# Weighting of the second mixture's outputs: half of it moved to ScalarE and to adds of whole quarters

## The chip, the cores and the metric

The kernel runs on one core of one Trainium2 chip. The metric is the device time of one execution in microseconds. Three timed runs of the kernel before gave 3606.56, 3611.05 and 3614.27 us, with a median of 3611.05 us. One more execution was recorded by the profiler; it took 3606.04 us, and its trace spans 3604.5 us.

## The reference

`x` holds 8192 nodes of 128 features. Four layers follow one another, each added to `x`: a graph convolution over a dense adjacency of 8192 x 8192, a mixture of eight experts, a graph attention over the same adjacency, and a second mixture of four experts whose router is a small graph attention over 524288 edges. Only the end of the last one matters here:

```python
scores = _layernorm(agg, ln_gamma, ln_beta).reshape(M, HEADS, NUM_EXPERTS).mean(1)
topk_s, topk_i = jax.lax.top_k(scores, TOP_K)          # TOP_K = 2
w = jax.nn.softmax(topk_s, axis=-1)
out = jnp.zeros_like(x)
for ei in range(NUM_EXPERTS):                          # 4
    g = jnp.where(topk_i == ei, w, 0.0).sum(-1)
    hh = jax.nn.gelu(x @ W1[ei] + b1[ei], approximate=False)
    out = out + g[..., None] * (hh @ W2[ei] + b2[ei])
```

Every expert's output for every node is computed, and each is weighted by `g`, which is zero for the two experts that the router didn't choose. `x` plus this sum is the kernel's output.

## The kernel before

The nodes are kept as 64 tiles of 128 (`T` = 64), node on the partition, feature along the free dimension. `resid` (128 partitions x 64 tiles x 128) is the running `x`. A block is four tiles (`SB4` = 4, 512 elements in a partition, `BANK`), so there are 16 blocks, and a quarter is four blocks, or 16 tiles (`TB`).

The outputs of the second mixture's four experts (`E1` = 4) are computed early, while the router's edges are gathered, and don't depend on the gates. Each expert's output for a block is a unit; the 64 units go to the tensor `unit_out` in HBM (`u_d`), 256 KB each. When the last edge group is done they come back, a block at a time, with all four experts side by side, 4 x 512 elements in a partition, 1 MB a block. They go into eight slots (line 393): slots 0 to 3 in the buffer `feat`, and 4 to 7 in the buffer `work`. Quarter 0 uses slots 0 to 3, quarter 1 slots 4 to 7, quarter 2 slots 0 to 3 again, and quarter 3 slots 4 to 7.

VectorE works through the router's end (lines 1447 to 1467) and then `best` (lines 793 to 815), which finds the two best experts of each node; ScalarE gives it one exponential in between (line 2137). The last instruction of `best` writes `gates` (128 x 64 x 8) and is signalled in `gates_ready`. Then comes the weighting, lines 1469 to 1480. For each quarter it waits for the four loads, and then runs, for each of the four experts and each of the 16 tiles, one scalar_tensor_tensor of 128x128: `resid` = slot x gate + `resid`, where the gate is one number per partition. `link` makes VectorE wait for the last of each 16. After the four experts of a quarter, `weighed` goes up by one.

SyncE (queue SP) issues the transfers in the order of its program, lines 566 to 581. It loads quarter 0, waits for `weighed` to be 1 (the router's sums are taken, so `work` is free), loads quarter 1, and then, for each quarter as it is weighed, first stores that quarter of `resid` (1 MB) to the output, and behind it, after quarters 0 and 1, issues the four loads of the quarter after next. The order of the engines' instructions is written by hand; nothing reorders it.

After its exponential at line 2137 ScalarE has no more work.

Of the kernel before, what the change touches and what calls it, by code (L numbers as in the profile page):

```python
# [10 lines left out]
ALU = mybir.AluOpType  # L11
ACT = mybir.ActivationFunctionType
AX = mybir.AxisListType

P = 128
BANK = 512
# [25 lines left out]
def build(nc, d, out):  # L42
# [4 lines left out]
    TB = IB // P  # L47
    E0, H0 = d["W1a"].shape[1], d["W1a"].shape[2]
    E1, H1 = d["W1b"].shape[1], d["W1b"].shape[2]
    C0, C1 = H0 // P, H1 // P  # L50
    SB4 = 4
# [44 lines left out]
    with ExitStack() as c:  # L96
        def sb(n, s, dt=F32):
            return c.enter_context(nc.sbuf_tensor(n, s, dt))

        def sem(n):  # L100
            return c.enter_context(nc.semaphore(n))
# [4 lines left out]
        resid = sb("resid", [P, T, P])  # L106
        feat = sb("feat", [P, T * 130])
        work = sb("work", [P, 18432])
# [23 lines left out]
        gates = sb("gates", [P, T, 8])  # L132
# [86 lines left out]
        featT = feat[:, 0:N]  # L219
# [118 lines left out]
        ln_ready = sem("ln_ready"); sub_ready = sem("sub_ready"); sq_ready = sem("sq_ready"); sq_used = sem("sq_used");  # L338
        tr_ready = sem("tr_ready"); tr_copied = sem("tr_copied")
        lg_ready = sem("lg_ready"); tops_done = sem("tops_done"); exp_ready = sem("exp_ready"); gates_ready = sem("gates_ready")  # L340
        unit_out = [sem("unit_out0"), sem("unit_out1")]; unit_kept = sem("unit_kept"); weighed = sem("weighed")
        h_ready = sem("h_ready"); hid_ready = sem("hid_ready"); y_ready = sem("y_ready");
        hx_ready = sem("hx_ready"); hx_copied = sem("hx_copied"); wext_ready = sem("wext_ready");
        mx_ready = sem("mx_ready"); mxt_ready = sem("mxt_ready"); mxd_ready = sem("mxd_ready"); mxb_ready = sem("mxb_ready")
# [5 lines left out]
        self_in = sem("self_in"); self_exp = sem("self_exp")  # L350
        last_in, LAST0 = edges_in, 16
        pt_in, PT0 = f_in, 16 * FT // FU
        gathered, GA0 = yg_in, 128 * NB
        oh_ready = sem("oh_ready"); ohp_ready = sem("ohp_ready"); oht_ready = sem("oht_ready"); dst_ready = sem("dst_ready")
        z_ready = sem("z_ready"); ez_ready = sem("ez_ready"); vals_ready = sem("vals_ready"); sum_ready = sem("sum_ready")
# [37 lines left out]
        slots = [(featT[:, s * 4 * BANK:(s + 1) * 4 * BANK], f_in[4 + s], 16 * FT // FU) for s in range(4)] + \  # L393
# [353 lines left out]
        def _(dve):  # L747
            link = Chain(dve, dve_c)
            nvar = [0]

            def bc(ap, shape, axis=2):
                return ap.unsqueeze(axis).to_broadcast(shape)
# [262 lines left out]
            for n, b in enumerate(ORD):  # L1015
                ts = slice(b * TB, (b + 1) * TB)
                rs, own = resid[:, ts, :], bc(dinv[:, ts], [P, TB, P])
# [74 lines left out]
            for k in range(NB):  # L1092
# [10 lines left out]
                for t in range(TB):  # L1103
                    g = ORD[k] * TB + t
                    ins = dve.scalar_tensor_tensor(resid[:, g, :], ps[:, kb + t // 4, (t % 4) * P:(t % 4 + 1) * P],
                                                   dinv[:, g:g + 1], resid[:, g, :], ALU.mult, ALU.add)
# [218 lines left out]
            rs = resid[:, (NB - 1) * TB:NB * TB, :]  # L1325
# [143 lines left out]
            for q in range(4):  # L1469
                for b in range(4 * q, 4 * q + 4):  # L1470
                    _, loaded, before = slots[b % 8]
                    dve.wait_ge(loaded, before + 16 * (b // 8 + 1))
                for e in range(E1):
                    for b in range(4 * q, 4 * q + 4):
                        for t in range(SB4):
                            g = b * SB4 + t
                            ins = dve.scalar_tensor_tensor(resid[:, g, :], slots[b % 8][0][:, e * BANK + t * P:e * BANK + (t + 1) * P],  # L1477
                                                           gates[:, g, e:e + 1], resid[:, g, :], ALU.mult, ALU.add)
                    link(ins)
                dve.sem_inc(weighed, 1)  # L1480


# [367 lines left out]
        def _(act):  # L1850
# [284 lines left out]
            root(lst[:, 1, :], nv[0])  # L2135
            act.wait_ge(tops_done, NB + 1)
            act.activation(wts[:, 0, :], wts[:, 0, :], ACT.Exp).then_inc(exp_ready, 1)


_ORDER = ["x", "adj", "adjT", "edge_index", "W0T", "b0", "Wr", "br", "lngb", "W1a", "b1a", "W2a", "b2a",  # L2140
# [45 lines left out]
```

## Time and profile before

| | |
|---|---|
| median of three runs | 3611.05 us |
| lowest and highest | 3606.56, 3614.27 us |
| profiled execution, its own time | 3606.04 us |
| span of its trace | 3604.5 us |
| TensorE, VectorE, ScalarE, GpSimd busy | 3004.4, 2157.9, 982.4, 1128.9 us |
| from the first weighting instruction to the end of the last | 3528.84 to 3598.96 us |

The profile is of one execution. Its page gives sums over the whole span, and the span in 40 equal slices with a digit for the busy share in each. A trace can also be asked for its chain of waits (what ended last, followed back to what released it), for a timeline of the instructions of a stretch, for groups of instructions by line and shape, and for each engine's busy time and the DMA engines' share in a chosen window. PE is TensorE, PEld its weight loads, DVE is VectorE, ACT ScalarE, POOL GpSimd and SPq the queue of SyncE. A name such as L1477 is a line of the kernel. Several instructions of one kind are merged into one row of a timeline with the time from the first's start to the last's end.

### The profile page before, as it was taken

How to read it: one execution, taken by the hardware profiler on the slowest of the kernel's cores; microseconds unless marked ns; L12 is line 12 of the kernel's file. 1: busy time of each engine (PE TensorE's matmuls, PEld its weight loads, DVE VectorE, ACT ScalarE, POOL GpSimd, SP SyncE). 2: the span in 40 equal slices, each digit the busy share in tenths (PEclk: the TensorE clock that was granted, in tenths of full speed). 3: DMA queues.
4: the chain of work that ended last, by engine and by line, in shares of the span. 5: the costliest groups of instructions: out<-in, count | busy, mean ns of one | idle time of the engine just before them, and what ended most of it. 6: DMA issues, size and time to landing. Idle time of an engine off the chain costs nothing.

```text
span 3604.5 us, 67242 instructions
## 1 busy us (share of the span) xinstructions
PE 3004.4 (83%) x24256; PEld 2870.7 (80%) x24262; DVE 2157.9 (60%) x3671; ACT 982.4 (27%) x1758; POOL 1128.9 (31%) x1038
## 2 busy tenths in 40 slices
PE   0378798999999998988846998998998997999960
PEld 0377798999999998878846997997998986777750
DVE  7988677752312001132135999999999992444449
ACT  4988311100000002655520000000000004666630
POOL 2000000037777677352330002002002001777740
PEclk9855899999999999998966999998999996999975
DMA  9899998998889896666624886776786752222234
GB/s 365 351 416 422 371 387 320 389 369 293 276 295 289 310 315 219 203 203 180 188 68 165 294 294 239 279 292 227 284 302 218 284 212 25 46 46 46 46 119 140
DMA packets 260060, 881.63 MB, mean 245 GB/s; under 512 B 59097, under 2 KB 125273, under 8 KB 172410
## 3 DMA queue, kind: packets, MB, share of 16 engines
q1 hardware_dynamic: 222714, 838.16, 64.8%
q0 software_dynamic: 31616, 23.40, 3.1%
q10 hardware_dynamic: 5632, 18.89, 1.4%
q8 instruction: 46, 0.75, 0.1%
q14 instruction: 52, 0.43, 0.0%
HBM read 824.26 MB, written 56.58 MB: 244 GB/s over the span
## 4 chain that ended last, share of the span: by engine, by line
PE 54%; issue 12%; DMA 12%; DVE 11%; ACT 7%; SPq 2%; POOL 1%; DVEq 1%; ACTq 0%; PEldq 0%; POOLq 0%
PE ps L1755 15%; PE ps L1598 15%; PE ps L1542 6%; DMA work<-in_adj 6%; DMA work<-in_adjT 4%; PE ps L1796 3%; PE ps L1787 3%; PE ps L1657 3%; PE ps L1645 3%; DVE work L1249 2%; ACT work L1860 2%; PE ps L1821 2%; DVE resid L1477 2%; DMA work<-expert_weights 1%; ACT work L2076 1%
## 5 line engine op out<-in xcount | busy, mean ns | idle before, releaser
L1755 PE MATMUL ps<-feat,work 128*128 x8192 | 938.9, 278 | 59.6 <-DVE work L1249 59.6
L1755 PEld LDWEIGHTS ps<-feat,work 128*128 128x128 f32 x8192 | 935.7, 195 | 63.4 <-issue 63.4
L1249 DVE SCALAR_TENSOR_TENSOR work<-work 128x2048 f32<-128x2048 f32 x256 | 593.7, 2336 | 18.2 <-DMA work<-in_adjT 15.5
L1598 PE MATMUL ps<-feat,work 128*128 (+1 forms) x5120 | 584.1, 278 | 13.1 <-DMA work<-in_adjT 13.1
L1598 PEld LDWEIGHTS ps<-feat,work 128*128 128x128 f32 x5120 | 582.2, 194 | 15.2 <-issue 14.0
L741 POOL DMA_INDIRECT work<-node_table,work x320 | 338.5, 1058 | 411.4 <-DVE work L1385 323.3
L678 POOL DMA_INDIRECT sorted_edges<-gates x384 | 396.4, 1032 | 143.6 <-issue 125.7
L1860 ACT ACTIVATE work<-work 128x2048 f32<-128x2048 f32 x160 | 306.9, 1926 | 324.2 <-DMA work<-in_adj 324.2
L1252 DVE TENSOR_SCALAR work<-work,fac 128x2048 f32<-128x2048 f32 x256 | 372.6, 1497 | 17.8 <-DMA work<-score_factors 17.3
L1542 PE MATMUL ps<-feat,work 128*128 x3072 | 348.3, 277 | 28.6 <-DMA work<-in_adjT 28.6
L1542 PEld LDWEIGHTS ps<-feat,work 128*128 128x128 f32 x3072 | 347.7, 194 | 29.5 <-issue 29.5
L722 POOL TENSOR_SCALAR edge<-edge 128x2048 f32<-128x2048 f32 x3 | 19.2, 6389 | 768.5 <-DVE edge L1289 768.5
L1123 DVE TENSOR_TENSOR work<-ps,work 128x512 f32<-128x512 f32 x40 | 27.7, 692 | 329.3 <-PE ps L1657 329.0
L2023 ACT ACTIVATE work<-ps,work 128x128 f32<-128x128 f32 x640 | 183.2, 372 | 122.8 <-PE ps L1645 120.9
L1657 PE MATMUL ps<-work 128*128 x1280 | 185.9, 291 | 34.9 <-ACT work L2023 34.8
L1645 PE MATMUL ps<-work 128*128 128x128 f32 x1280 | 183.7, 290 | 22.6 <-DMA work<-expert_weights 18.4
L1657 PEld LDWEIGHTS ps<-work 128*128 128x128 f32 x1280 | 167.1, 204 | 41.1 <-issue 38.8
L1927 ACT ACTIVATE work<-edge 128x2048 f32<-128x2048 f32 x12 | 22.9, 1912 | 625.3 <-DVE edge L761 625.3
L1645 PEld LDWEIGHTS ps<-work 128*128 128x128 f32 x1280 | 166.8, 204 | 28.4 <-issue 25.8
L1526 PE MATMUL ps<-work,edge 128*128 128x64 bf16 x1152 | 148.0, 303 | 20.2 <-issue 14.2
L1526 PEld LDWEIGHTS ps<-work,edge 128*128 128x128 bf16 x1152 | 135.9, 147 | 32.2 <-DVE work L912 16.0
L633 POOL TENSOR_TENSOR fac<-deg 128x16 f32<-128x16 f32 x4 | 1.4, 349 | 477.2 <-ACT deg L1891 431.9
(360 smaller groups left out, 3489.3 us busy)
## 6 DMA issues: line engine op xcount, KB each, us to landing
work<-in_adjT SPq DMA_DIRECT2D x512, 1024.0 KB
work<-in_adj SPq DMA_DIRECT2D x160, 1024.0 KB, 9.8
work<-expert_weights SPq DMA_DIRECT2D x160, 322.0 KB, 3.6
unit_out<-work SPq DMA_DIRECT2D x64, 256.0 KB, 2.1
expert_rows<-zeros_b SPq DMA_DIRECT2D x4, 2560.0 KB, 13.4
work<-expert_rows SPq DMA_DIRECT2D x40, 256.0 KB
expert_out<-work SPq DMA_DIRECT2D x40, 256.0 KB
work<-score_factors ACTq DMA_DIRECT2D x8, 1024.0 KB, 9.9
```

Of the source, the lines that this page charges most:

```text
L678: pool.indirect_dma_start(sorted_d, bass.IndirectOffsetOnAxis(ap=stg[:, m % 2, 0, n:n + 1], axis=0), stg[:, m % 2, 1, n:n + 1], None, boun ...
L741: pool.indirect_dma_start(gt[:, r, k, :], None, table_d, bass.IndirectOffsetOnAxis(ap=srci[:, r, k:k + 1], axis=0), bounds_check=node_boun ...
L1249: dve.scalar_tensor_tensor(at6[r], at6[r], 0.0, prod[s], ALU.is_gt, ALU.mult).then_inc(e_ready, 1)
L1252: dve.tensor_scalar(prod[s], qb[:, 0, :], fac[:, 0, j], fac[:, 1, j], ALU.mult, ALU.max).then_inc(p_ready, 1)
L1526: ins = pe.matmul(ps[:, 6, 0:T], ohq[:, r, g, :, b], coh[:, r, g, :, b], start=False, stop=False, skip_group_check=True)
L1542: return pe.matmul(ps[:, t // 3, (t % 3) * 129:(t % 3 + 1) * 129], at, feath[:, j, 0:129], start=False, stop=False, skip_group_check=True)
L1598: return pe.matmul(ps[:, kb + t // 4, (t % 4) * P:(t % 4 + 1) * P], at, featx[:, j, :], start=False, stop=False, skip_group_check=True)
L1645: ins = pe.matmul(ps[:, 1 + r, h * P:(h + 1) * P], wt[slot // 4][:, slot % 4, h * P:(h + 1) * P], xTs[:, k % 2, (j % 4) * P:(j % 4 + 1) * ...
L1657: ins = pe.matmul(ps[:, 3 + k % 2, (j % 4) * P:(j % 4 + 1) * P], fhid[:, r, h, :], w2r[:, bass.ds(ex, 1), h, :], start=(h == 0), stop=(h = ...
L1755: ins = pe.matmul(ps[:, t // 3, (t % 3) * 129:(t % 3 + 1) * 129], at6[r][:, t * P:(t + 1) * P], feath[:, j, 0:129], start=False, stop=Fals ...
L1860: act.activation(ring[r], ring[r], ACT.Copy, accum_out=deg4[:, t, c:c + 1]).then_inc(row_summed, 1)
L2023: ins = act.activation(fhid[:, r, h, :], ps[:, 1 + r, h * P:(h + 1) * P], ACT.Gelu, bias=wt[slot // 4][:, slot % 4, BT + h:BT + h + 1])
```

## The change

ScalarE gets a loop of its own behind its last exponential. It waits for `gates_ready`, and for each quarter for the same loads as VectorE. Then it multiplies the outputs of experts 2 and 3 by their gates, in place in the slots, one activation of 128x128 (Identity, with the gate as a scale per partition) for each tile: 32 a quarter. After each expert of a quarter `scaled` goes up by one. VectorE keeps its 16 instructions a quarter for each of experts 0 and 1. For experts 2 and 3 it waits for `scaled` and adds the whole quarter, 128 x 2048, in one tensor_tensor. `four` gives the slots of `feat` and of `work` as one view of four blocks, which makes that possible. SyncE's program is as before.

```diff
+        unit_kept = sem("unit_kept"); weighed = sem("weighed"); scaled = sem("scaled")
...
+        four = [v.rearrange("p (b e w) -> p b e w", b=4, e=E1) for v in (featT[:, 0:16 * BANK], work[:, 0:16 * BANK])]
...
                 for b in range(4 * q, 4 * q + 4):
                     _, loaded, before = slots[b % 8]
                     dve.wait_ge(loaded, before + 16 * (b // 8 + 1))
-                for e in range(E1):
+                for e in range(2):
                     for b in range(4 * q, 4 * q + 4):
                         for t in range(SB4):
                             g = b * SB4 + t
                             ins = dve.scalar_tensor_tensor(resid[:, g, :], slots[b % 8][0][:, e * BANK + t * P:e * BANK + (t + 1) * P],
                                                            gates[:, g, e:e + 1], resid[:, g, :], ALU.mult, ALU.add)
                     link(ins)
+                rs = resid[:, q * TB:(q + 1) * TB, :].rearrange("p (b t) f -> p b (t f)", b=4)
+                for e in range(2, E1):
+                    dve.wait_ge(scaled, q * 2 + e - 1)
+                    link(dve.tensor_tensor(rs, rs, four[q % 2][:, :, e, :], ALU.add))
                 dve.sem_inc(weighed, 1)
...
             act.activation(wts[:, 0, :], wts[:, 0, :], ACT.Exp).then_inc(exp_ready, 1)
+            act.wait_ge(gates_ready, 1)
+            for q in range(4):
+                for b in range(4 * q, 4 * q + 4):
+                    _, loaded, before = slots[b % 8]
+                    act.wait_ge(loaded, before + 16 * (b // 8 + 1))
+                for e in range(2, E1):
+                    for b in range(4 * q, 4 * q + 4):
+                        for t in range(SB4):
+                            g = b * SB4 + t
+                            part = slots[b % 8][0][:, e * BANK + t * P:e * BANK + (t + 1) * P]
+                            ins = act.activation(part, part, ACT.Identity, scale=gates[:, g, e:e + 1])
+                    ins.then_inc(scaled, 1)
```

## Rows read from the trace of the kernel before

**Rows 1.** The page: busy time (share) of each engine, and two engines' 40 slices

```profile
PE 3004.4 (83%) x24256; PEld 2870.7 (80%) x24262; DVE 2157.9 (60%) x3671; ACT 982.4 (27%) x1758; POOL 1128.9 (31%) x1038
...
PE   0378798999999998988846998998998997999960
...
DVE  7988677752312001132135999999999992444449
```

**Rows 2.** The chain that ended last, from 3528 us: start us, us, what

```profile
3528.84 4.30 DVE resid L1477 x16
...
3533.17 4.30 DVE resid L1477 x16
...
3594.67 4.29 DVE resid L1477 x16
```

**Rows 3.** Timeline from 3523 us: start us, us, instructions [idle before <-releaser]

```profile
3523.84 0.26 ACT L2137 ACTIVATE wts<-wts 128x64 f32<-128x64 f32 x1 [20.17 <-DVE wts L804]
...
3528.84 17.26 DVE L1477 SCALAR_TENSOR_TENSOR resid<-feat,gates,resid 128x128 f32<-128x128 f32 x64
3546.19 0.39 SPq L578 DMA_DIRECT2D out<-resid  x1
3546.41 17.26 DVE L1477 SCALAR_TENSOR_TENSOR resid<-work,gates,resid 128x128 f32<-128x128 f32 x64 [0.31 <-DVE resid L1477]
3546.62 4.79 SPq L568 DMA_DIRECT2D feat<-unit_out  x4
3563.76 0.38 SPq L578 DMA_DIRECT2D out<-resid  x1
3564.00 17.26 DVE L1477 SCALAR_TENSOR_TENSOR resid<-feat,gates,resid 128x128 f32<-128x128 f32 x64 [0.32 <-DVE resid L1477]
3564.19 4.85 SPq L568 DMA_DIRECT2D work<-unit_out  x4
3581.34 18.08 SPq L578 DMA_DIRECT2D out<-resid  x2
3581.57 17.39 DVE L1477 SCALAR_TENSOR_TENSOR resid<-work,gates,resid 128x128 f32<-128x128 f32 x64 [0.30 <-DVE resid L1477]
```

**Rows 4.** VectorE's groups, shapes apart: out<-in xcount | busy us, mean ns | idle before

```profile
L1249 DVE SCALAR_TENSOR_TENSOR work<-work 128x2048 f32<-128x2048 f32 x256 | 593.7, 2336 | 18.2 <-DMA work<-in_adjT 15.5
...
L1024 DVE TENSOR_TENSOR resid<-resid,work 128x2048 f32<-128x2048 f32 x4 | 9.2, 2293 | 36.7 <-DMA work<-in_x 36.7
```

**Rows 5.** Timeline of ScalarE from 114.0 us and from 1408.2 us

```profile
114.03 0.29 ACT L1878 ACTIVATE work<-feat 128x128 f32<-128x128 f32 x1
114.23 0.19 ACT L1878 ACTIVATION_READ_ACCUMULATOR work<-feat 128x1 f32 x1
114.32 0.29 ACT L1878 ACTIVATE work<-feat 128x128 f32<-128x128 f32 x1
...
1408.20 1.14 ACT L2023 ACTIVATE work<-ps,work 128x128 f32<-128x128 f32 x4 [1.19 <-PE ps L1645]
```

**Rows 6.** ScalarE's groups over the whole span, shapes apart

```profile
L2023 ACT ACTIVATE work<-ps,work 128x128 f32<-128x128 f32 x640 | 183.2, 372 | 122.8 <-PE ps L1645 120.9 <-issue 1.6
...
L2076 ACT ACTIVATE work<-ps,b1b 128x512 f32<-128x512 f32 x64 | 44.1, 689 | 5.9 <-PE ps L1787 3.9 <-issue 1.3
...
L2015 ACT ACTIVATE work<-ps 128x512 f32<-128x512 f32 x40 | 24.2, 604 | 156.5 <-PE ps L1636 154.3
...
L2137 ACT ACT_TABLE_LOAD x1 | 1.3, 1283 | 0.0
```

**Rows 7.** Window: length, busy us of PE, PEld, DVE, ACT, POOL; clock, DMA share, GB/s

```profile
112.00:117.00 5.00, 0.00 (x0) 0.00 (x0) 4.85 (x26) 4.88 (x23) 0.00 (x0) 1.00 1.01 419
```

**Rows 8.** Windows of one microsecond in the tail, columns as before

```profile
3492.00:3493.00 1.00, 0.00 (x0) 0.00 (x0) 1.00 (x1) 0.00 (x0) 0.00 (x0) 0.50 0.42 131
...
3504.00:3505.00 1.00, 0.00 (x0) 0.00 (x0) 0.97 (x2) 0.00 (x0) 0.00 (x0) 0.50 0.10 37
3547.00:3548.00 1.00, 0.00 (x0) 0.00 (x0) 1.00 (x6) 0.00 (x0) 0.00 (x0) 0.50 0.82 234
3549.00:3550.00 1.00, 0.00 (x0) 0.00 (x0) 1.00 (x5) 0.00 (x0) 0.00 (x0) 0.50 1.03 281
...
3553.00:3554.00 1.00, 0.00 (x0) 0.00 (x0) 1.00 (x5) 0.00 (x0) 0.00 (x0) 0.50 1.03 401
3558.00:3559.00 1.00, 0.00 (x0) 0.00 (x0) 1.00 (x5) 0.00 (x0) 0.00 (x0) 0.50 1.05 387
3562.00:3563.00 1.00, 0.00 (x0) 0.00 (x0) 1.00 (x5) 0.00 (x0) 0.00 (x0) 0.50 0.27 94
...
3580.00:3581.00 1.00, 0.00 (x0) 0.00 (x0) 1.00 (x5) 0.00 (x0) 0.00 (x0) 0.50 0.09 35
3603.00:3604.00 1.00, 0.00 (x0) 0.00 (x0) 0.00 (x0) 0.00 (x0) 0.00 (x0) 0.50 0.65 187
```

More of the change, by code:

```diff
@@ L340, in build @@
         lg_ready = sem("lg_ready"); tops_done = sem("tops_done"); exp_ready = sem("exp_ready"); gates_ready = sem("gates_ready")
-        unit_out = [sem("unit_out0"), sem("unit_out1")]; unit_kept = sem("unit_kept"); weighed = sem("weighed")
+        unit_out = [sem("unit_out0"), sem("unit_out1")]; unit_kept = sem("unit_kept"); weighed = sem("weighed"); scaled = sem("scaled")
         h_ready = sem("h_ready"); hid_ready = sem("hid_ready"); y_ready = sem("y_ready");
```

## The prediction, made before the changed kernel ran

> **What bounds the kernel now.** I read the page's totals and its 40 slices first, then the chain of work that ended last, then the timeline of the tail, then the DMA share in windows of one microsecond. The page shows TensorE at 83% of the span, and the last of the 40 slices with TensorE at 0 and VectorE at 9 tenths [rows 1]. So what the change touches is not what fills the kernel, but it lies at its end, where only one thing counts at a time. The chain of waits says which: from 3528.84 us on it is line 1477 alone, sixteen groups of 16 instructions, the first and the last of which are shown, to 3594.67 + 4.29 = 3598.96 us [rows 2]. That is 70.12 us, then 5.5 us for the last store. In this stretch ScalarE does nothing, and VectorE is never held up by a load: its idle time between quarters is 0.30 to 0.32 us [rows 3]. Whatever shortens VectorE's 70.12 us shortens the kernel, until a load or ScalarE is later than VectorE.
>
> **What the change does to VectorE.** Quarters start at 3528.84, 3546.41, 3564.00 and 3581.57 [rows 3], so one takes 17.57 us, with groups of 16 starting 4.33 us apart [rows 2]. Two of the four groups stay: 8.65 us. The other two become one tensor_tensor of 128x2048 each. The nearest row is line 1024, the same operation, resid and work as inputs, 2.293 us [rows 4]; its operand is contiguous where the new one steps over four runs of 512. From above stands line 1249, 2.336 us for 128x2048 of the three-operand form [rows 4], which over eight adds would be 0.3 us more; nothing in the rows lets an fp32 add of two tensors be quicker. I take 2.29. With 0.03 us between linked instructions (4.33 against 4.30 [rows 2]) a quarter's work is 8.65 + 2.32 + 2.29 = 13.27 us, and 13.56 with the 0.29 us of handover. The waits on `scaled` hold nothing else: behind them on VectorE are only the adds that need them. VectorE by itself would need 3 x 13.56 + 13.27 = 53.95 us, 16.2 us less than now.
>
> **What it puts on ScalarE.** 32 activations of 128x128 a quarter, SBUF to SBUF, with a scale read per partition. No row has just that. From below: line 1878, 128x128 in SBUF, takes 0.29 us and is followed 0.20 us after its start by its accumulator read [rows 5], so 0.20 us from start to start without one. Reading a value per partition costs 0.689 - 0.604 = 0.085 us, by line 2076 (with it) against line 2015 (without), both 128x512 from PSUM [rows 6]. Line 2023, which has such an operand, runs four in 1.14 us with a duration of 0.372 us each: (1.14 - 0.372) / 3 = 0.256 us apart, out of PSUM [rows 5, 6]. From above: no overlap at all, 0.372 us. I take 0.20 + 0.085 = 0.285 us, since it is built from the SBUF row. VectorE wants the first scaled expert 8.65 us and the second 10.97 us after a quarter's start; ScalarE has them after 16 x 0.285 = 4.6 us and 32 x 0.285 = 9.1 us. So it is hidden, with 1.8 us to spare. ScalarE was free already when it did the exponential of line 2137; should a table load stand before the first scaling (1.28 us [rows 6]), that fits in the spare time too. Do the two engines disturb each other? In 112 to 117 us VectorE and ScalarE were 4.85 and 4.88 of 5.00 us busy with DMA at 419 GB/s [rows 7], and that is where line 1878 ran at its 0.20 us. I price this at nothing. The 128 new instructions are straight code at the end of ScalarE's stream and can be fetched while it waits; VectorE's 256 in the same stretch show no gap to speak of.
>
> The Trainium skill ("ScalarE: Activation LUTs", What ACT_TABLE_LOAD costs) gives an activation 186 ns plus 0.833 ns for each element, 93 ns more for each operand read by pointer, and 93 ns of overlap between neighbours. The 0.29 us of line 1878 agrees. With one pointer its estimate is 0.293 us, and nothing changes; if the zero bias were read by pointer as well it would be 0.386 us, which is the second rival below.
>
> **What becomes late: the loads.** Quarters 2 and 3 are loaded into the slots of quarters 0 and 1 once those are weighed. SP first issues the store of the finished quarter (1 MB), then four loads of 1 MB [rows 3]. Quarter 0 ended at 3546.41 - 0.29 = 3546.12 us; the first bytes moved at about 3547.2 and the last at about 3562.3 us (share 0.82 of the microsecond from 3547, 0.27 of that from 3562) [rows 8]. That is 16.2 us; quarter 1 gives 3563.70 to 3580.1, 16.4 us. I take 16.3 us. To that I add 0.5 us from the last byte until the waiting engine goes on: between 0 and the 0.85 us that lie between the last byte of the last store (3603.65 us) and the span's end [rows 8]. So 16.8 us. Today VectorE has 17.57 us for this and the load is hidden by less than a microsecond; the new quarter of 13.56 us doesn't hide it. This is the wait that takes the place of part of the work removed.
>
> **The sum**, in microseconds from 3528.84. Quarter 0 ends at 13.27, quarter 1 at 13.56 + 13.27 = 26.83. Quarter 2's data: 13.27 + 16.8 = 30.1, so VectorE and ScalarE idle 3 us, and quarter 2 ends at 30.1 + 13.27 = 43.4. SP issues quarter 1's store and quarter 3's loads at 26.9, behind transfers that run until 13.27 + 16.3 = 29.6. Queued so, they have no start of their own to wait for. Their length: the store moves at about 290 GB/s and the loads at about 390 GB/s [rows 8], 1.05 MB / 290 + 4.19 MB / 390 = 3.6 + 10.8 = 14.4 us from below; the whole stream as it ran, 3547.2 to 3562.3, 15.1 us from above. I take 14.8: data at 29.6 + 14.8 + 0.5 = 44.9. VectorE is free at 43.7, so it idles another 1.2 us, and ends at 44.9 + 13.3 = 58.2. Against 70.1 that is 11.9 us less. The last store stays as it is, 5.5 us.
>
> The profiled execution took 3606.04 us with a span of 3604.5 us; less 11.9 that is 3594.1 us. It lies 5 us under the median of the three timed runs, 3611.05 us (3606.56 to 3614.27). Timed runs are what is forecast, so I take the median: 3611.05 - 11.9 = 3599.1 us.
>
> **The rivals.**
> First, the loads keep up: the reload is not limited by bandwidth but by something that moves with its trigger, or it runs quicker when queued. Then VectorE alone counts, 16.2 us less: 3594.9 us. For it: loads without a store ahead ran from 3492.6 to 3504.1 us, 11.5 us, and windows reach over 400 GB/s [rows 8]. Against it: the two streams with a store took 16.2 and 16.4 us with the DMA engines near full, and a share of 1 has no room. Chance 0.17.
> The Trainium skill ("DMA: Bandwidth & Descriptors", Anatomy of one DMA) fits one transfer, from the other kind of queue, with 2.0 us and 436 GB/s. The estimate for 5.24 MB is 14.0 us, by which the loads would nearly keep up; the trace has 16.2 us, and it decides.
> Second, ScalarE is late for the second expert: at 0.386 us a piece it is done after 12.4 us instead of 9.1, and quarter 0 ends at 14.75. Then quarter 2 starts at 31.6 and ends at 46.3, quarter 3's data is there at 46.4 and ScalarE's part of it ends at 58.7, VectorE's at 61.1: 9.0 us less, 3602.0 us. With the 0.372 us bound nearly the same. Against it: line 2023 shows neighbours overlapping. Chance 0.12.
> Third, the other side: ScalarE is so slow at small scalings that it becomes the bound. Quarters 0, 2 and 3 then each take 32 p, with 2.3 us behind, and the load between: 96 p + 21.4 us. This equals today's 70.1 at p = 0.51 us and is 7.2 us worse at p = 0.58; at 0.60 it gives 79.0 us, 8.9 us slower, 3620 us. No row of a 128-wide activation is above 0.372 us. Chance 0.03.
> Fourth, the saving is there but small, because the stream of quarter 3 doesn't queue neatly, the load of quarter 2 is slowed by the store in front, or executions differ by other things: 3604 to 3608 us. Chance 0.08.
>
> **How the numbers follow.** The forecast has 0.60; its own range is 14.4 to 15.1 us for the second stream, 0 to 0.85 us for the landing, and some 3 us of spread between medians: 3595 to 3603. The range for 8 in 10 takes in the first two rivals: 3592 to 3606. A difference of 0.2%, 7.2 us, is about the least that a measurement of this kernel tells from none. The forecast is 0.33%, the first rival 0.45%, the second 0.25%. With the spread of the runs faster has 0.86, the same 0.11, slower 0.03.
>
> **What would show it.** Right: in each quarter of the tail 32 instructions of line 1477 and two tensor_tensor of 2.29 us; activations of 128x128 starting 0.26 to 0.30 us apart, done before VectorE asks; VectorE idle before quarter 2 by about 3 us and before quarter 3 by about 1 us, released by the transfer into `feat` and into `work`; the DMA engines full from the first reload to the last with no gap between. Wrong: the adds waiting for ScalarE (second or third rival), or quarters 13.56 us apart with no idle time (first rival). A tensor_tensor well above 2.3 us with stepped operands would overturn VectorE's part.

## The result, and the profile after

The changed kernel took 3590.34 us by the median of four runs (3589.72 to 3593.19), beside 3611.37 us for the kernel before (four runs, 3606.56 to 3614.27). The ratio is 0.9944, with a 95% interval of 0.9932 to 0.9957. It is 21.0 us faster, where 11.9 us were predicted, and it lies 1.7 us under the stated range.

The profiled execution took 3590.45 us with a span of 3588.9 us, 15.6 us less than that of before. VectorE has 16.0 us less of work and ScalarE 37.1 us more. TensorE, whose instructions are the same, is busy for 4.6 us less.

```profile
PE 2999.8 (84%) x24256; PEld 2866.5 (80%) x24262; DVE 2141.9 (60%) x3551; ACT 1019.5 (28%) x1886; POOL 1128.0 (31%) x1038
```

The timeline of the tail, to be read beside [rows 3]. Line 1478 is the old line 1477, line 1484 the new add, 2153 the new scaling, 579 and 569 the store and the loads:

```profile
3525.35 9.45 ACT L2153 ACTIVATE feat<-feat,gates 128x128 f32<-128x128 f32 x32 [4.74 <-DVE gates L815]
3525.35 8.62 DVE L1478 SCALAR_TENSOR_TENSOR resid<-feat,gates,resid 128x128 f32<-128x128 f32 x32
3534.00 4.62 DVE L1484 TENSOR_TENSOR resid<-resid,feat 128x2048 f32<-128x2048 f32 x2
3534.71 9.44 ACT L2153 ACTIVATE work<-work,gates 128x128 f32<-128x128 f32 x32
3538.70 0.39 SPq L579 DMA_DIRECT2D out<-resid  x1
3538.92 8.62 DVE L1478 SCALAR_TENSOR_TENSOR resid<-work,gates,resid 128x128 f32<-128x128 f32 x32 [0.30 <-DVE resid L1484]
3539.13 4.79 SPq L569 DMA_DIRECT2D feat<-unit_out  x4
3547.57 4.62 DVE L1484 TENSOR_TENSOR resid<-resid,work 128x2048 f32<-128x2048 f32 x2
3552.27 0.38 SPq L579 DMA_DIRECT2D out<-resid  x1
3552.70 5.65 SPq L569 DMA_DIRECT2D work<-unit_out  x4
3556.33 9.46 ACT L2153 ACTIVATE feat<-feat,gates 128x128 f32<-128x128 f32 x32 [12.18 <-DMA feat<-unit_out]
3556.34 8.62 DVE L1478 SCALAR_TENSOR_TENSOR resid<-feat,gates,resid 128x128 f32<-128x128 f32 x32 [4.15 <-DMA feat<-unit_out]
3564.99 4.62 DVE L1484 TENSOR_TENSOR resid<-resid,feat 128x2048 f32<-128x2048 f32 x2
3569.69 14.14 SPq L579 DMA_DIRECT2D out<-resid  x2
3570.08 9.45 ACT L2153 ACTIVATE work<-work,gates 128x128 f32<-128x128 f32 x32 [4.29 <-DMA work<-unit_out]
3570.09 8.62 DVE L1478 SCALAR_TENSOR_TENSOR resid<-work,gates,resid 128x128 f32<-128x128 f32 x32 [0.48 <-DMA work<-unit_out]
3578.74 4.62 DVE L1484 TENSOR_TENSOR resid<-resid,work 128x2048 f32<-128x2048 f32 x2
```

The first quarter starts at 3525.35. A quarter's work is 8.62 + 4.62 us, and no add waits for ScalarE. The two new waits are 4.15 us for the loads into `feat` and 0.48 us for those into `work`; about 0.3 us of each would be there as handover in any case. In the chain of waits the one long piece that is not an engine's work is the second of these transfers (columns: start us, us, what):

```profile
3549.90 2.30 DVE resid L1484
...
3552.70 3.50 SPq L569
...
3557.64 12.33 DMA work<-unit_out
...
3570.09 4.30 DVE resid L1478 x16
...
3581.07 2.29 DVE resid L1484
```

The tail runs from 3525.35 to 3581.07 + 2.29 = 3583.36 us: 58.01 us, where the prediction said 58.2 and before had 70.12. So the change is worth 12.1 us there, and the other 8.9 us of the 21.0 are not in the tail. In the profiled pair 3.5 us of them lie ahead of it: the changed kernel comes to its first weighting instruction at 3525.35 and the kernel before at 3528.84 [rows 3], with the same instructions until then. The remaining 5.3 us are between the kernel before's profiled execution, 3606.04 us, and its median. Is that chance, or did the edit act where it changed nothing? The first four experiments ask this.

### The profile page after: what moved, and what is told of

It is laid out like the page before. It is cut to its first block, busy times and chain, and to the rows that moved or that the text cites. A ratio compares the mean times of both kernels' runs of the same rounds, so it can differ in the third digit from the quotient of the medians.

```text
span 3588.9 us, 67266 instructions
## 1 busy us (share of the span) xinstructions
PE 2999.8 (84%) x24256; PEld 2866.5 (80%) x24262; DVE 2141.9 (60%) x3551; ACT 1019.5 (28%) x1886; POOL 1128.0 (31%) x1038
## 4 chain that ended last, share of the span: by engine, by line
PE 55%; DMA 12%; issue 12%; DVE 10%; ACT 7%; SPq 2%; POOL 1%; DVEq 1%; ACTq 0%; PEldq 0%; POOLq 0%
PE ps L1760 15%; PE ps L1603 15%; PE ps L1547 6%; DMA work<-in_adj 6%; PE ps L1801 4%; DMA work<-in_adjT 3%; PE ps L1792 3%; PE ps L1662 3%; PE ps L1650 3%; DVE work L1250 2%; ACT work L1865 2%; PE ps L1826 2%; DMA work<-expert_weights 2%; ACT work L2081 1%; ACT work L2084 1%
## 5 line engine op out<-in xcount | busy, mean ns | idle before, releaser
L1760 PE MATMUL ps<-feat,work 128*128 x8192 | 939.4, 279 | 58.2 <-DVE work L1250 58.2
L1603 PEld LDWEIGHTS ps<-feat,work 128*128 128x128 f32 x5120 | 584.2, 195 | 12.4 <-issue 11.4
L1253 DVE TENSOR_SCALAR work<-work,fac 128x2048 f32<-128x2048 f32 x256 | 372.9, 1500 | 17.6 <-DMA work<-score_factors 17.1
L1531 PEld LDWEIGHTS ps<-work,edge 128*128 128x128 bf16 x1152 | 135.8, 147 | 32.4 <-DVE work L913 16.2
```

Source lines behind the costliest of these rows:

```text
L1253: dve.tensor_scalar(prod[s], qb[:, 0, :], fac[:, 0, j], fac[:, 1, j], ALU.mult, ALU.max).then_inc(p_ready, 1)
L1531: ins = pe.matmul(ps[:, 6, 0:T], ohq[:, r, g, :, b], coh[:, r, g, :, b], start=False, stop=False, skip_group_check=True)
L1603: return pe.matmul(ps[:, kb + t // 4, (t % 4) * P:(t % 4 + 1) * P], at, featx[:, j, :], start=False, stop=False, skip_group_check=True)
L1760: ins = pe.matmul(ps[:, t // 3, (t % 3) * 129:(t % 3 + 1) * 129], at6[r][:, t * P:(t + 1) * P], feath[:, j, 0:129], start=False, stop=Fals ...
```

## The experiments

Every comparison below is between kernels on one chip, with the kernel before among them. There are three such groups: the first four experiments, the next four, and the last three. The edits are shown against the changed kernel.

### The kernel before, again, and the changed kernel, again

> The kernel before, unchanged, against itself. The changed kernel was 21.0 us faster by the medians, while its tail (first weighting instruction to the end of the last) shortened only from 70.1 to 58.0 us, 12.1 us. Theory A, spread: the missing 9 us are differences of whole executions that have nothing to do with the edit; then this pair differs by up to some 4 us and its trace reaches the first weighting instruction anywhere within several us of 3528.8 us. Theory B, a systematic effect of the edit on the earlier stages: this kernel reproduces its time within 2 us, reaches the weighting at 3528 to 3533 us, and the changed kernel always reaches it earlier.

The kernel before against itself gave 3605.98 us (12 runs, 3601.95 to 3614.45) beside 3604.92 us (27 runs, 3596.24 to 3613.61), ratio 1.0006 (0.9996 to 1.0016). Single executions of one kernel on one chip lie up to 17 us apart. Its trace reaches the weighting at 3532.78 us, 3.9 us later than the first one, and its tail is 70.11 us, as in the first. This doesn't decide between the theories. The two medians are 1.1 us apart, and 3532.78 us lies within the 3528 to 3533 us of theory B. It only shows that arrivals of one and the same kernel differ by 3.9 us, as much as the 3.5 us that were to be explained.

> The changed kernel, unchanged, on the same chip as the kernel before. Theory A (spread): 10 to 15 us faster than the kernel before (the 12.1 us of the tail), about 0.3 to 0.4%. Theory B (the edit also speeds earlier stages): 19 to 23 us faster again. Tail again 58 us under both.

It took 3598.31 us (10 runs, 3590.48 to 3602.98), ratio 0.9975 (0.9965 to 0.9986): 6.6 us faster by the medians, 9 us by the ratio. That is less than theory A's 10 to 15 by the medians, and far from theory B's 19 to 23. This time the changed kernel reached the weighting at 3537.20 us, later than either trace of the kernel before, and its tail was 58.70 us. Theory B wanted the changed kernel always to reach its tail earlier, and it doesn't.

### ScalarE's scaling alone

```diff
-                for e in range(2):
+                for e in range(E1):
...
-                rs = resid[:, q * TB:(q + 1) * TB, :].rearrange("p (b t) f -> p b (t f)", b=4)
-                for e in range(2, E1):
-                    dve.wait_ge(scaled, q * 2 + e - 1)
-                    link(dve.tensor_tensor(rs, rs, four[q % 2][:, :, e, :], ALU.add))
+                dve.wait_ge(scaled, q * 2 + 2)
...
+                if q:
+                    act.wait_ge(scaled, 2 * q)
...
-                            ins = act.activation(part, part, ACT.Identity, scale=gates[:, g, e:e + 1])
+                            k = (e - 2) * 16 + g % 16
+                            ins = act.activation(edge[:, 8192 + k * P:8192 + (k + 1) * P], part, ACT.Identity, scale=gates[:, g, e:e + 1])
```

> ScalarE's 128 scalings alone: they write into an unused part of the edge buffer, nobody reads them, and VectorE keeps all 256 of its instructions (it only waits for ScalarE before it signals a quarter). The output is the full one. Theory A: the time of the kernel before within 3 us, tail 70.1 us, scalings 0.295 us apart and VectorE's at 0.27 us as before, so the two engines don't slow each other. Theory B with its cause in ScalarE's longer program: 7 to 10 us faster with a tail of 70 us.

It took 3607.57 us (12 runs), ratio 0.9999 (0.9989 to 1.001), and reached the weighting at 3531.76 us. Its tail was 3584.57 + 17.39 - 3531.76 = 70.20 us (the last instructions are not shown). ScalarE's longer program does not make it faster. Nor does ScalarE disturb VectorE:

```profile
3531.76 9.45 ACT L2153 ACTIVATE edge<-feat,gates 128x128 f32<-128x128 f32 x32 [4.74 <-DVE gates L815]
3531.76 17.26 DVE L1478 SCALAR_TENSOR_TENSOR resid<-feat,gates,resid 128x128 f32<-128x128 f32 x64
...
3549.14 0.39 SPq L579 DMA_DIRECT2D out<-resid  x1
...
3566.14 9.45 ACT L2153 ACTIVATE edge<-feat,gates 128x128 f32<-128x128 f32 x32 [15.44 <-DMA feat<-unit_out]
```

VectorE's 64 instructions take 17.26 us beside ScalarE's, as in [rows 3] without them. This kernel also shows what before hid: since ScalarE waits for each load, its start gives the moment when the data is usable, 3566.14 us. Quarter 0 ended at 3531.76 + 17.26 = 3549.02 us, so the reload takes 17.1 us, not 16.8.

### VectorE's adds alone

```diff
                 for e in range(2, E1):
-                    dve.wait_ge(scaled, q * 2 + e - 1)
                     link(dve.tensor_tensor(rs, rs, four[q % 2][:, :, e, :], ALU.add))
...
-            act.wait_ge(gates_ready, 1)
-            for q in range(4):
...
-                            ins = act.activation(part, part, ACT.Identity, scale=gates[:, g, e:e + 1])
-                    ins.then_inc(scaled, 1)
```

> VectorE's part alone: ScalarE's loop and the waits for it are left out, so the outputs of experts 2 and 3 are added without their weights. Both theories: tail 58 us as in the changed kernel, since ScalarE ended 1.5 us ahead of VectorE's need in each quarter and the loads, not ScalarE, held quarters 2 and 3 up. Theory A: the time of the changed kernel within 3 us. Theory B with its cause in ScalarE's program: 7 to 9 us slower than the changed kernel, with the difference before the tail.

The outputs of experts 2 and 3 are added without their weights. It took 3592.47 us (6 runs, 3586.81 to 3596.85), ratio 0.9964 (0.9949 to 0.9978). The weighting ran from 3526.93 to 3580.54 + 4.62 = 3585.16 us: 58.23 us; the two traces of the changed kernel have 58.01 and 58.70. Leaving ScalarE out shortens nothing, so ScalarE is fully covered. By the median it is 6 us faster than the changed kernel on that chip, outside the 3 us that theory A allowed. The intervals of the two ratios overlap, and the tails are alike, so if it is a difference it lies ahead of the tail. It is the opposite of the 7 to 9 us slower that theory B wanted.

### Loads ahead of the store, and stores last

```diff
                 sp.wait_ge(weighed, q + 2)
-                sp.dma_start(outs[q], resid[:, q * TB:(q + 1) * TB, :]).then_inc(out_done, 16)
                 if q < 2:
                     for b in range(4 * (q + 2), 4 * (q + 3)):
                         load_units(b)
+                sp.dma_start(outs[q], resid[:, q * TB:(q + 1) * TB, :]).then_inc(out_done, 16)
```

> The changed kernel, but SyncE issues the four loads of the quarter after next ahead of the finished quarter's store instead of behind it. In the changed kernel VectorE idles 4.2 us before quarter 2 and 0.5 to 1.2 us before quarter 3. Theory L (the reload with the store in front of it is what holds the tail up): quarter 2's idle time goes, since four loads alone take 13.2 to 14.1 us from issue to use and VectorE needs 13.6 for quarter 1; quarter 3 keeps 0.5 to 1.3 us, and the tail falls from 58.0 to 54.5 to 55.5 us. Rival S (the transfers share the bandwidth whatever their order, only their sum counts): quarter 2's wait stays near 4 us and the tail at 57 to 58 us. Time against the kernel before: L 15.5 us faster, S 12 us faster, both with some 4 us of spread from one execution to the next.

It took 3597.88 us (11 runs) beside 3611.38 us (16 runs), ratio 0.9963 (0.9949 to 0.9976): 13.5 us by the medians, between the 15.5 us of theory L and the 12 us of S, so the times don't decide. The tail went from 3526.85 to 3576.69 + 4.62 = 3581.31 us, 54.46 us. The waits of VectorE:

```profile
3540.20 2.35 SPq L569 DMA_DIRECT2D feat<-unit_out  x4
...
3554.01 8.62 DVE L1478 SCALAR_TENSOR_TENSOR resid<-feat,gates,resid 128x128 f32<-128x128 f32 x32 [0.32 <-DMA feat<-unit_out]
...
3568.04 8.61 DVE L1478 SCALAR_TENSOR_TENSOR resid<-work,gates,resid 128x128 f32<-128x128 f32 x32 [0.77 <-DMA work<-unit_out]
```

The 4.15 us before quarter 2 became the 0.32 us of an ordinary handover; before quarter 3, 0.77 us are left. Quarter 0's end is 3535.50 + 4.62 = 3540.12 us (not shown) and ScalarE starts on the reloaded data at 3553.91 us (not shown), so four loads without a store in front are usable 13.8 us after the quarter's end. By the tail theory L holds and S falls: same bytes, other order.

For the next kernel the stores of quarters 0 and 1 both go behind quarter 3's loads:

```diff
                 sp.wait_ge(weighed, q + 2)
-                sp.dma_start(outs[q], resid[:, q * TB:(q + 1) * TB, :]).then_inc(out_done, 16)
                 if q < 2:
                     for b in range(4 * (q + 2), 4 * (q + 3)):
                         load_units(b)
+                for k in [(), (0, 1), (2,), (3,)][q]:
+                    sp.dma_start(outs[k], resid[:, k * TB:(k + 1) * TB, :]).then_inc(out_done, 16)
```

> The changed kernel with the stores of quarters 0 and 1 both issued behind quarter 3's loads, so that no load has a store in front. Theory L: both waits for loads nearly vanish, quarters start 13.56 us apart, tail 54.0 to 54.6 us: what VectorE alone needs (the first rival of the prediction), 16 us under the kernel before. Rival S: tail 57 us, as for loads first.

It took 3590.43 us (6 runs, 3588.25 to 3597.28), ratio 0.9946 (0.9930 to 0.9963). That is 21.0 us under the kernel before by the medians, where its tail accounts for 16.1; the interval takes in both. In the trace the weighting starts at 3530.34 us and ends with these instructions:

```profile
3557.50 8.61 DVE L1479 SCALAR_TENSOR_TENSOR resid<-feat,gates,resid 128x128 f32<-128x128 f32 x32 [0.32 <-DMA feat<-unit_out]
...
3571.13 8.62 DVE L1479 SCALAR_TENSOR_TENSOR resid<-work,gates,resid 128x128 f32<-128x128 f32 x32 [0.37 <-DMA work<-unit_out]
3579.78 4.62 DVE L1485 TENSOR_TENSOR resid<-resid,work 128x2048 f32<-128x2048 f32 x2
```

3579.78 + 4.62 - 3530.34 = 54.06 us, against the 53.95 us that the prediction gave VectorE by itself. VectorE's work and the loads now end together: quarter 0 ends at 3543.61 us and ScalarE starts on the data that take its place at 3557.44 us (not shown), 13.8 us later, where VectorE needs 13.56 us a quarter. A faster VectorE would only wait for the loads again.

### Three experts on ScalarE

```diff
-                for e in range(2):
+                for e in range(1):
...
-                for e in range(2, E1):
-                    dve.wait_ge(scaled, q * 2 + e - 1)
+                for e in range(1, E1):
+                    dve.wait_ge(scaled, q * 3 + e)
...
-                for e in range(2, E1):
+                for e in range(1, E1):
```

> The changed kernel with three experts scaled by ScalarE instead of two (48 activations a quarter), VectorE keeping 16 of its instructions and making three whole adds. Theory: ScalarE then binds, at 48 x 0.295 = 14.2 us a quarter with the last add of 2.3 us behind it: quarter 0 ends at 16.5 us, quarter 2's data is there at about 34, quarter 3's at about 48.5, tail 64.6 us, with VectorE waiting for ScalarE before the adds. Rival (only VectorE's own work and the loads count): tail 56 us, since VectorE's own part falls to 11.3 us a quarter.

```profile
3543.23 14.12 ACT L2153 ACTIVATE feat<-feat,gates 128x128 f32<-128x128 f32 x48 [4.74 <-DVE gates L815]
3543.23 4.29 DVE L1478 SCALAR_TENSOR_TENSOR resid<-feat,gates,resid 128x128 f32<-128x128 f32 x16
3548.11 2.29 DVE L1484 TENSOR_TENSOR resid<-resid,feat 128x2048 f32<-128x2048 f32 x1 [0.59 <-ACT feat L2153]
3552.78 2.29 DVE L1484 TENSOR_TENSOR resid<-resid,feat 128x2048 f32<-128x2048 f32 x1 [2.38 <-ACT feat L2153]
...
3605.31 2.29 DVE L1484 TENSOR_TENSOR resid<-resid,work 128x2048 f32<-128x2048 f32 x1 [2.38 <-ACT work L2153]
```

The adds wait 2.38 us each for ScalarE, and the tail is 3605.31 + 2.29 - 3543.23 = 64.37 us; 64.6 was expected. The adds wait for ScalarE here, as they would have in the prediction's second and third rivals. The single time, 3614.71 us, is above the kernel before's median, 3611.38 us, although its tail is 5.7 us shorter: this execution came to the weighting only at 3543.23 us, the latest of all traces.

### The last quarter in halves

```diff
-                sp.dma_start(outs[q], resid[:, q * TB:(q + 1) * TB, :]).then_inc(out_done, 16)
...
-            sp.wait_ge(out_done, 64)
+                for k in [(), (0, 1), (2,), ()][q]:
+                    sp.dma_start(outs[k], resid[:, k * TB:(k + 1) * TB, :]).then_inc(out_done, 16)
+            for h in range(2):
+                sp.wait_ge(weighed, 5 + h)
+                sp.dma_start(outs[3][:, 8 * h:8 * h + 8, :], resid[:, 3 * TB + 8 * h:3 * TB + 8 * h + 8, :]).then_inc(out_done, 16)
+            sp.wait_ge(out_done, 80)
...
-                for e in range(2, E1):
-                    dve.wait_ge(scaled, q * 2 + e - 1)
-                    link(dve.tensor_tensor(rs, rs, four[q % 2][:, :, e, :], ALU.add))
-                dve.sem_inc(weighed, 1)
+                for lo in ((0, 2) if q == 3 else (0,)):
+                    hb = slice(lo, lo + 2) if q == 3 else slice(0, 4)
+                    for e in range(2, E1):
+                        dve.wait_ge(scaled, q * 2 + e - 1)
+                        link(dve.tensor_tensor(rs[:, hb], rs[:, hb], four[q % 2][:, hb, e, :], ALU.add))
+                    dve.sem_inc(weighed, 1)
```

> Stores last, as before, and the last quarter's two adds made in halves, with a store of its own for each half. The adds cost 0.4 us more, the store behind the last instruction is half as long (1.8 us of transfer less). From the first weighting instruction to the end of the span: 58.4 us, against 59.8 us for stores last, 63.5 us for the changed kernel and 75.7 us before; so 17 us faster than the kernel before if nothing else moves. Rival: what follows the last instruction is a fixed cost, and it stays at 5.5 us: 60.2 us.

From the first weighting instruction, 3538.72 us, to the span's end, 3596.9 us, it is 58.2 us; stores last has 3589.9 - 3530.34 = 59.6, the changed kernel 3588.9 - 3525.35 = 63.6. The 58.4 us expected are met. These are its last instructions:

```profile
3588.11 2.48 DVE L1490 TENSOR_TENSOR resid<-resid,work 128x1024 f32<-128x1024 f32 x2
3590.73 2.95 SPq L586 DMA_DIRECT2D out<-resid  x2
3590.74 2.48 DVE L1490 TENSOR_TENSOR resid<-resid,work 128x1024 f32<-128x1024 f32 x2 [0.15 <-DVE resid L1490]
```

The adds take 3590.74 + 2.48 - 3588.11 = 5.1 us instead of 4.6, and behind them come 3.7 us instead of 5.5, so the rival of a fixed cost falls. The timed runs can't show 1.4 us: 3592.43 us (6 runs, 3585.74 to 3603.67), ratio 0.9949 (0.9929 to 0.9969).

### The size again, and the price of the operand

> The changed kernel a third time, for the size of the change alone. Ten traces so far, of kernels whose instructions up to the first weighting are the same, reach it between 3525.3 and 3543.2 us, and single executions of the kernel before lie 18 us apart. Theory A (tail 12.1 us shorter, the rest chance): 8 to 16 us faster than the kernel before on this chip, tail 58.0 to 58.7 us. Theory B (21 us, as in the first comparison): 19 us or more faster. The first comparison had 21.0 and the second 6.6 us by the medians.

3598.80 us (12 runs, 3590.48 to 3608.22) beside 3608.82 us (23 runs, 3598.96 to 3625.11), ratio 0.9972 (0.9958 to 0.9987): 10 us. The tail was 58.22 us, from 3525.19 us on. Both are as theory A wanted.

> Stores last, again, beside the changed kernel on the same chip. By the tails (54.1 against 58.0 us) it is 4 us faster than the changed kernel and 16 us faster than the kernel before; with the spread seen, anywhere from 1 slower to 9 faster than the changed kernel, and 12 to 20 us faster than the kernel before.

3595.30 us (12 runs, 3584.62 to 3605.97), ratio 0.9962 (0.9944 to 0.9979): 13.5 us faster than the kernel before and 3.5 us faster than the changed kernel by the medians. The tail was 3584.25 + 4.62 - 3534.36 = 54.51 us, 3.7 us shorter. The intervals of the two ratios overlap, so that stores last has the shorter tail is shown, and by the times that it is faster is likely. Quarter 2's data came 14.4 us after quarter 0's end in this trace, and VectorE waited for them 0.82 us.

For the last kernel the scale is a constant:

```diff
-                            ins = act.activation(part, part, ACT.Identity, scale=gates[:, g, e:e + 1])
+                            ins = act.activation(part, part, ACT.Identity, scale=0.5)
```

> The changed kernel with a constant 0.5 as the scale of ScalarE's instructions in place of the gate read per partition, so the output is not weighted as it should be. It measures what the operand costs: with it the activations start 0.295 us apart. Prediction's bound (line 1878): 0.20 us apart without it, 6.4 us for 32. Rival: the in-place write to SBUF costs, not the operand, and they stay 0.29 us apart. The tail stays at 58 us under both, since the loads hold it.

```profile
3534.67 6.49 ACT L2153 ACTIVATE feat<-feat 128x128 f32<-128x128 f32 x32 [4.73 <-DVE gates L815]
```

32 of them take 6.49 us, against 9.45 us with the gate as operand: (9.45 - 6.49) / 32 = 0.093 us for the operand. One instruction lasts 293 ns here and 385 to 388 ns, in the mean, in the changed kernel with the gate (lines not shown). Each of the 31 others starts before its forerunner ends, so from start to start it is (6.49 - 0.293) / 31 = 0.20 us, which is the bound that line 1878 gave, and with the gate (9.45 - 0.386) / 31 = 0.292 us. The 0.295 us of the expectations is the whole divided by 32. The tail was 3588.75 + 4.62 - 3534.67 = 58.70 us, as expected. The Trainium skill ("ScalarE: Activation LUTs", What ACT_TABLE_LOAD costs) gives about 93 ns for an operand read by pointer. The trace agrees: 0.093 us.

### Where the spread comes from

Thirteen traces of nine different kernels are the same program up to the first weighting. They reach it between 3525.2 and 3543.2 us, on average at 3532.0, with a standard deviation of 5.5 us. The largest part of that goes with the length of one stage, the first mixture's experts (the matmuls of line 1645, from their first to their last): it takes from 429.6 to 442.7 us. These are windows of it in the kernel with the loads first, which had the shortest (columns as in [rows 7]; the clock is the mean that was granted in the window, 1.00 being the full level). The last line of each group is the whole stage:

```profile
1650.00:1700.00 50.00, 42.23 (x356) 40.54 (x356) 13.48 (x29) 25.20 (x78) 2.03 (x3) 1.00 0.59 171
...
1750.00:1800.00 50.00, 43.67 (x374) 42.13 (x374) 7.23 (x20) 27.22 (x86) 11.65 (x12) 1.00 0.59 172
...
1400.30:1829.90 429.60, 362.12 (x2913) 348.67 (x2914) 98.41 (x249) 241.38 (x727) 168.70 (x163) 0.95 0.64 190
```

And in the kernel with the halves, which had the longest:

```profile
1650.00:1700.00 50.00, 46.15 (x335) 44.86 (x334) 8.49 (x22) 23.83 (x76) 1.00 (x1) 0.83 0.47 139
...
1750.00:1800.00 50.00, 44.16 (x315) 42.61 (x314) 2.52 (x4) 22.72 (x71) 14.94 (x15) 0.83 0.51 154
...
1398.80:1841.50 442.70, 375.79 (x2913) 363.23 (x2914) 98.97 (x249) 240.99 (x727) 168.72 (x163) 0.91 0.62 184
```

The same matmuls are busy for 362.12 us in the one and 375.79 us in the other, at a granted clock of 0.95 and 0.91. In the two windows shown the clock is full with the loads first and 0.83 with the halves. They are the two that differ most; in the last piece of the stage, from 1800 us on, it is the other way round, 0.83 and 0.88. Over the thirteen traces the length of this stage and its granted clock have a correlation of -0.78, and it and the arrival at the weighting one of 0.77. The stage in which the router gathers its rows adds some more, 445.2 to 452.1 us. The clock can't be all of it: the kernel before and the one with the halves both have 0.91 in this stage, and it takes 435.4 us in the one and 442.7 in the other. The timed executions say the same. In 157 of them the clock over the whole span is on record, and within one kernel on one chip it and the time have a correlation of -0.49, so it goes with about a quarter of the variance. Nothing here was made to vary the clock. That it makes part of the difference is what the rows suggest, not what an experiment shows, and the rest stays open.

## Why the prediction was right and wrong

**What bounds the tail** was right: line 1477 alone, and nothing behind it but the last store, which stays 5.5 us.

**VectorE's part** was right: 13.27 us a quarter predicted, 3538.62 - 3525.35 = 13.27 us measured, with an add of 2.29 us in spite of its stepped operand.

**ScalarE's part** was near: 0.285 us from start to start taken, 0.292 us measured, and 9.45 us for the 32 instead of 9.1. The term for the operand was too small, 0.085 from PSUM rows against 0.093 us. It had no effect, since 9.45 us is still ahead of the 10.97 us at which VectorE asks; the adds alone gave the same tail. The second rival had them 0.386 us apart, with the zero bias as a second operand. That is not what happens: 0.386 us is how long one instruction lasts, and they start 0.292 us apart, 0.093 us more than with a constant scale, which is one operand.

**The loads** were right as a mechanism and a little off in size. Quarter 2's data was predicted 30.1 us after the start and came after 3556.34 - 3525.35 = 31.0; quarter 3's was predicted after 44.9 and came after 44.7. From quarter 0's end to usable data the reload takes 17.1 us with nothing queued behind it (the scaling alone). In that trace its last bytes move at about 3565.2 us, 16.2 us after the quarter's end, as the prediction had it, and ScalarE goes on at 3566.14 us, 0.9 us later, where 0.5 us were taken. In the changed kernel it is 3556.33 - 3538.62 = 17.7 us. SyncE issues the next store and loads 4 us before these data are there, and the prediction took them to stay strictly behind. The microsecond from 3555 moves 352 GB/s at a DMA share of 1.15, that from 3553 387 GB/s at 1.05. This suggests that the store's bytes went between the last ones of the loads, but no run shows it by itself; in the kernel with three experts, where the store comes 2.8 us ahead of the data, the reload took 16.9 us. The second transfer in turn ended sooner than was taken. The errors cancel, and the tail is 58.0 instead of 58.2 us. That it is so close is luck: the changed kernel's three traces have 58.0, 58.7 and 58.2 us, with waits of 0.48, 1.16 and 0.70 us before quarter 3.

**The time** was wrong, and the step that failed is a term of the range in "How the numbers follow": "some 3 us of spread between medians". It was mis-sized: with one and the same edit the medians differed by 21.0, 6.6 and 10.0 us, while the tails differed by 11.4 to 12.1. Three runs of the kernel before had been shown, and they alone were 7.7 us apart; the experiments have 17, 18 and 26 us between the executions of one kernel on one chip. With a standard deviation of 4 to 7 us for one run, the difference of two medians of four runs is uncertain by some 3 to 5 us, before any doubt about the mechanism. By this the range should have reached at least 5 us beyond the first rival's 3594.9 us. In the first comparison the whole difference is 12.1 us of tail, 3.5 us by which the changed kernel's profiled execution reached its tail earlier, and 5.3 us by which the median of the kernel before lay over its profiled execution. These make up 20.9 of the 21.0 us. The last two had the other sign when the kernels ran again, with the edit the same: the changed kernel arrived at 3537.20 us and the kernel before at 3532.78, and the latter's profiled execution, 3609.97 us, lay above its median, 3605.98.

The later comparisons, with 10 and 12 runs of the changed kernel, give 0.9975 and 0.9972. A tail shorter by 12.1 us is 0.9966, inside both intervals. It is not inside that of the first comparison, 0.9932 to 0.9957. Chance alone is a weak account of that: all four of its runs of the changed kernel were at or below 3593.2 us, and only 4 of the 22 in the two later comparisons are. Whether they simply fell well, or something in that comparison favoured the changed kernel, stays open. That the edit itself speeds the earlier stages by 9 us is ruled out by the two later comparisons: they show 6.6 and 10.0 us in all for the same kernel, and even the ends of their intervals allow no more than 12.6 and 15.2 us.

**The chances.** Faster was given 0.86, and faster it is, in all three comparisons. The size of 21.0 us is not: the mechanism accounts for 11.4 to 12.1 us in every pair of traces. The fourth rival was meant for a saving that other differences between executions make small; that such differences can as well make it large was left out of the range. One sum of the third rival is off: at 0.58 us a piece 96 x 0.58 + 21.4 is 77.1, which is 7.0 us worse than 70.1 and not 7.2; nothing else uses it.

## What to carry to other kernels

Where a chain of per-tile multiply-adds is the tail of a kernel and ScalarE is idle there, it pays to have ScalarE scale in place and VectorE add whole quarters. 16 instructions that took 4.33 us together became one of 2.3, and ScalarE is hidden as long as its share a quarter ends before the last add is due; a third expert on it turned the wait round. Whoever shortens work that hides a transfer should look at what is queued in front of that transfer: putting the finished quarter's store behind the next loads gave back the 3.7 to 4.0 us that the change had turned into a wait. It ends there: with the loads usable 13.8 us after a quarter's end and VectorE at 13.6 us, both would have to become shorter for more. And the spread of whole executions belongs in the range of a forecast as a term of its own, taken from the runs shown; a trace that is the same up to the edited place tells it from the edit's effect.

## What the runs showed of the hardware

ScalarE's activations of 128x128 start 0.20 us apart with a constant scale and 0.292 us apart with a scale read per partition. They do so with VectorE at work on the same buffers and, in quarter 1, with the DMA engines at work, and beside them VectorE's own 17.26 us for 64 instructions didn't change by more than 0.01 us in any quarter.

A store of 1 MB in front of four loads of 1 MB delays their data from 13.8 us after the quarter's end (3540.12 to 3553.91 us in the kernel with the loads first) to 17.1 us (3549.02 to 3566.14 us in the kernel with the scaling alone).

The granted TensorE clock of one stage of the same program differs from execution to execution, 0.89 to 0.95 over some 435 us. The stage's length differs by 13 us, more than the whole effect of this change, and goes with the clock in part only.
